# A two-layer sequence model on one core: 36 pipeline turns written out in place of a loop over pairs of turns

### Which function is being tuned?

```python
x = hidden                                    # [32, 512, 256]
x = x + global_latent_attn(rmsnorm(x, norm1_w), ...)   # 16 heads, causal
x = x + local_gqa_attn(rmsnorm(x, norm2_w), ...)       # 16 heads, causal, window 64
# ternary-weight layer on a Hadamard-turned, 4-bit quantized input (the gate)
xq = _quantize_activations(x @ H); gate = einsum('bsi,oi->bso', xq, wq)
# linear recurrence over the tokens, complex diagonal state
h = diag_lambda * h + bu_t;  s = einsum('bth,dh->btd', hs, C).real + inputs * D_skip
# top-1 routing to 8 experts, capacity 1.25 * tokens / 8
h = relu(einsum('ecd,edf->ecf', ein, W1)); eout = einsum('ecf,efd->ecd', h, W2)
```

### Which lines change?

All turns are emitted by one Python loop with an integer t. There is no hardware loop around them any more, every wait has a constant target and every address a constant offset. The order inside a turn and the number of turns are as before.

```diff
@@ def pipeline(eng, ...):
                 weave(*[stage(t + off, (b + off) % 2) for off, stage in stages if runs(t, off)], *more)
-            for t in range(-2, 2):
-                turn(t, t % 2)
-            with eng.Fori(1, NSEQ // 2 - 1) as i:
-                turn(i * 2, 0)
-                turn(i * 2 + 1, 1)
-            for t in range(NSEQ - 2, NSEQ + TURNS_AFTER):
+            for t in range(-2, NSEQ + TURNS_AFTER):
                 turn(t, t % 2)
```

### Where does the old version spend its time?

How to read it: one execution, slowest core, us unless ns; L and a number is a source line. 1 busy time by engine, 2 the same in 40 slices (tenths; PEclk the granted TensorE clock), 3 DMA queues, 4 the chain that set the end, 5 groups by cost and what they waited for, 6 DMA issues and landing times. The chain is left out here.

```text
span 4974.6 us, 82268 instructions
## 1 busy us (share of the span) xinstructions
PE 4247.7 (85%) x25352; PEld 2455.7 (49%) x25352; DVE 3064.8 (62%) x5652; ACT 2320.2 (47%) x5098; POOL 2277.2 (46%) x2578
## 2 busy tenths in 40 slices
PE   5888888888888888888888888888777999999997
PEld 3444444444444444444444444444444666666665
DVE  6577676766667676767666676767654443443333
ACT  4655454545555554545455455545421333333333
POOL 2445444544444444544444444444543545545554
PEclk8899888998989898989898898889888999999999
DMA  9100000000000000000000000100003445444442
GB/s 311 52 26 27 23 22 23 22 24 31 22 23 28 25 23 24 26 23 22 23 31 23 23 23 23 31 23 24 21 22 112 138 124 143 120 121 117 125 131 72
DMA packets 238021, 279.53 MB, mean 56 GB/s; under 512 B 33549, under 2 KB 216911, under 8 KB 237520
## 3 DMA queue, kind: packets, MB, share of 16 engines
q1 hardware_dynamic: 202192, 197.48, 13.1%
q0 software_dynamic: 35328, 75.89, 5.8%
HBM read 167.43 MB, written 126.75 MB: 59 GB/s over the span
## 5 line engine op out<-in xcount | busy, mean ns | idle before, releaser
L1233 ACT ACTIVATE probs_all<-score 128x384 f32<-128x384 f32 (+2 forms) x2560 | 1112.4, 503 | 1087.4 <-PE score L943 1085.2
L771 POOL TENSOR_SCALAR_AFFINE_SELECT probs_all<-probs_all 128x512 f32<-128x512 f32 x1024 | 731.2, 714 | 1879.5 <-ACT probs_all L1233 1820.5
L970 PE MATMUL work<-probs_all,v_sb 128*32 128x192 f32 (+4 forms) x8192 | 685.6, 404 | 111.2 <-issue 93.5
L943 PE MATMUL score<-qT,kT 64*128 64x384 f16 (+2 forms) x2560 | 572.1, 363 | 222.6 <-ACT probs_all L1233 215.4
L943 PEld LDWEIGHTS score<-qT,kT 64*128 64x128 f16 x2560 | 160.2, 94 | 731.2 <-ACT probs_all L1233 369.8
L895 PE MATMUL work<-wo,attnT 128*128 128x256 f32 x1024 | 301.8, 447 | 106.5 <-DVE attnT L1533 106.5
L778 POOL TENSOR_SCALAR_AFFINE_SELECT probs_all<-probs_all 128x512 f32<-128x512 f32 (+1 forms) x512 | 344.3, 672 | 66.2
L970 PEld LDWEIGHTS work<-probs_all,v_sb 128*32 128x32 f32 x8192 | 169.0, 112 | 338.2 <-issue 273.3
L1055 PE MATMUL work<-zT,bT 128*128 128x512 f32 x512 | 278.8, 683 | 53.4 <-DVE xT L1573 52.9
L895 PEld LDWEIGHTS work<-wo,attnT 128*128 128x128 f32 x1024 | 216.0, 222 | 165.4 <-issue 121.5
L1146 PE MATMUL work<-qx,probs_all 128*128 128x256 f32 x1280 | 281.4, 380 | 4.9 <-DVE probs_all L1863 2.9
(11 more groups left out here) (262 smaller groups left out, 8271.0 us busy)
## 6 DMA issues: line engine op xcount, KB each, us to landing
slots<-zeros SPq DMA_DIRECT2D x72, 520.0 KB, 9.1
x_in<-in_x SPq DMA_DIRECT2D x32, 512.0 KB, 4.3
x<-in_x SPq DMA_DIRECT2D x32, 512.0 KB, 3.8
kept_x<-x SPq DMA_DIRECT2D x32, 512.0 KB, 2.9
kept_s<-s_out SPq DMA_DIRECT2D x32, 512.0 KB, 3.1
xn<-slots SPq DMA_DIRECT2D x20, 520.0 KB, 4.0
qk<-slots SPq DMA_DIRECT2D x20, 520.0 KB, 4.0
qT<-in_W SPq DMA_DIRECT2D x8, 1024.0 KB
```

What stands on the lines that cost most here:

```text
L771: tri = pool.affine_select(out=pr[:, :, 0:P], in_=pr[:, :, 0:P], compare_op=ALU.is_ge, fill=0.0, base=0, pattern=[[0, GH], [1, P]], channe ...
L943: mm(score[c % 3][:, 0:heads * w].rearrange("p (h w) -> p h w", h=heads), kT[kind][rows_, kb, g // 2, :], qT[kind][rows_, at:at + heads, k ...
L970: last = mm(bank(name)[32 * j:32 * j + 32, kb * P:kb * P + w], v_sb[2 if kind else b][:, kb, 2 * (g // 2) + j % 2, :], pr[:, j, :], start= ...
L1233: f(pr[:, h0:h0 + 2 * heads - 1:2, :], score[chunk % 3][:, 0:heads * w].rearrange("p (h w) -> p h w", h=heads), ACT.Exp, scale=HD ** -0.5) ...
```

### What were the times without the change?

| What | Before |
|---|---|
| time, median of 3 | 4973.46 us |
| time of the profiled execution | 4976.68 us |
| its span | 4974.6 us |
| instructions in the profile | 82268 |
| PE busy | 4247.7 us (85%) |
| DVE / ACT / POOL busy | 3064.8 / 2320.2 / 2277.2 us |
| DMA queues q8 and q14, kind instruction | 4.11 MB in 251 packets and 2.05 MB in 250 packets |

### What was expected?

PE was taken to set the pace, with about 10 us lost per jump. Between sums of 130 and 142 us, 138 us were taken off 4973.5 us, giving 4835 us, between 4820 and 4860 us.

### Did it help?

Change in run time: -2.8%.

The kernel with all turns written out takes 4833.78 us (median of 4 runs, 4831.72 to 4837.02), against 4973.03 us before (4 runs): a ratio of 0.9716, 95% interval 0.9703 to 0.9730, or 139.3 us less.

A forecast was written before the change was run, and what follows sets the result against it.

The forecast's parts named there:

- PE's idle time ahead of the first value matmuls of a turn: After each jump back, PE stands idle on the path that sets the end: 93.5 us in 26 gaps, 7.2 us per jump.
- PE is busy about nine tenths of a turn: In the turns, PE sets the pace, busy about nine tenths of a turn, and the other engines wait for it.
- both terms of the sum: Per jump of about 10 us: 7.2 us of PE idle gaps, and the remaining 3 us matmuls at the lower clock.
- Each engine stops at its own jump: At the loop's jump back, the gaps were read as each engine fetching its code anew; 7.2 us per jump on PE.
- the constant waits bring nothing by themselves: In the written-out turns, waits with constant targets were claimed to give no gain of their own.
- two sums: Over 26 turns: 142 us less at 109.54 us each, or 130 us less at 10 us for each of 13 jumps.
- The way to the other side: Straight code comes in no faster than after a jump: 28 turns pay 10 us each, 5115 us; chance of slower 0.02.

### Why was the prediction right, and where a step of it was off?

**The main cause.** The loop's jump back to its head was the main cost. A turn is measured here from its store of the x1 rows to the next turn's, and 26 turns, with 13 of the jumps among them, lie between the stores of turns 3 and 29. In the kernel before, a turn with a jump took 119.83 us on average and one without 110.20 us, so each jump cost 9.6 us, and 13 x 9.6 = 125 us of the 140.2 us by which these 26 turns became shorter. The cost follows the number of jumps: with seven passes of four turns, 6 jumps were left, their turns took 119.81 us against 110.47 us for the others, and the kernel took 4921.67 us; with two passes of fourteen, one was left, its turn took 118.76 us against 110.32 us, and the kernel took 4866.08 us.

**Where in the turn it sits: right.** The forecast read PE's idle time ahead of the first value matmuls of a turn as the path. PE stood there for 7.2 us per jump before (93.5 us in 26 gaps), and after the change it does not; its idle time ahead of all value matmuls fell from 111.2 to 14.1 us over the whole kernel. Its remark that PE is busy about nine tenths of a turn was too high: 94.13 of 110.20 us without a jump and 98.33 of 119.83 us with one are 85% and 82%. That PE sets the pace across the jump is shown all the same, by the runs with single engines written out below.

**How a jump's cost is made up: both terms of the sum were off, and they cancelled.** The forecast took the whole gap of 7.2 us as lost and about 3 us more for matmuls at the lower clock. Per turn, a jump made PE's idle time only 5.4 us longer (21.50 against 16.07 us): 1.8 us of the gap came back as shorter waits elsewhere in the turn. The same 662 matmuls kept PE busy 4.2 us longer (98.33 against 94.13 us), at a granted clock of 0.871 over the turn against 0.921. Together that is 9.6 us, near the 10 us of the forecast.

**Each engine stops at its own jump: supported, and the stops hide one another.** With PE alone written out the kernel fell by 82.4 us (4976.24 to 4893.81 us), with all engines but PE by nothing that is clear of the noise (4970.31 us, ratio 0.9991, interval 0.9982 to 1.0001), with PE and ACT by 130.3 us (4975.90 to 4845.59 us), and with all of them by 139.3 us. The surcharge of a jump on its turn was 9.6 us in the kernel before, 9.4 us with all but PE written out, 2.7 us with PE written out, and 0.9 us with PE and ACT. So PE's stop covered the others'. Once it was gone, ACT's showed: it was idle for 2.8 us ahead of its first exponentials after each jump (36.5 us in 13 gaps), and PE's next scores waited for it. At the first seam that gap was 2.79 us, against 1.03 us of idle time at the same place in the written-out kernel, so the jump's part of it was about 1.8 us. With PE and ACT written out, DVE and POOL showed gaps that were 1.6 us longer than without a jump (3.48 against 1.85 us, and 2.64 against 1.03 us), and 13 x 0.9 = 12 us of jump cost remained.

That the stops are the fetching of code is supported by the DMA queues, with 9 instruction packets in the 20 us around a jump against 3 around the seam inside a pass and 2 with all turns written out. No run isolated the fetch from the jump. The Trainium skill, "Advanced Engine Details and Errata", section "Control Flow Timing", puts a compare-and-branch at about 108 ns. The stops measured here, 1.6 to 7.2 us, are far above that, and so are not the branch instruction's own time.

**The step that was off: "the constant waits bring nothing by themselves".** In the kernel before, a semaphore's target is computed in the loop from the loop's register; in the one after it is a constant. Turns in that loop without any jump took 110.20 us, against 109.62 us written out: 26 x 0.58 = 15 us of the gain. With two passes of fourteen turns, one jump was left and 81992 instructions against 71467. Its 26 turns took 26.7 us more than the written-out ones, of which the jump explains 8.4 us. Most of this second cost is again matmul time: PE is busy for 94.13 us per turn in the loop and for 93.69 us written out, at a granted clock of 0.921 and 0.927. It is tied to the loops of PE and ACT: the turns without a jump took 110.47 us with PE alone written out, 110.01 us with all but PE, and 109.57 us with PE and ACT, where DVE, POOL and SyncE still ran the loop with computed targets. Each of these means is from one execution, whose single turns differ by 1 to 3 us. So the loop costs something besides its jumps; that the computed targets are the reason is not shown, as no run kept the loop and made the targets constant.

**The sum, and some luck in it.** The forecast had two sums, 130 us (10 us for each of 13 jumps) and 142 us (all 26 turns at 109.54 us, the length of one turn without a jump), and took 138 us between them, without a cause for the difference. The average turn without a jump had been 110.20 us, and the written-out turns came to 109.62 us, by chance nearly the one that was read. So the second sum contained the second cost without naming it. That 138 us were forecast and 139.3 us measured (4833.78 us against 4835) is closer than the terms deserve.

**The way to the other side.** Straight code that comes in no faster than after a jump would have made every turn about 120 us. The written-out turns are 109.62 us on average, and the longest of the 26 is 111.25 us: no stop of that kind shows in straight code.

### What carries over to other kernels?

Measure the same event once per iteration and compare iterations with and without the jump back. The difference times the number of jumps was most of what unrolling gave here (125 of 140 us), and a few larger bodies in place of one written-out program get part of it. Do it for all engines that are coupled, or at least for the one on the critical path and the one that feeds it; unrolling all engines but the one on the path gained nothing clear of the noise here. Take the average of the jump-free iterations, not one of them, and look at the instruction count of what was built before trusting that an experiment contains what it should.

### What did the runs show of the hardware?

- A taken jump to the head of the body of two turns (2648 matmuls and weight loads on PE) stopped PE for 6.7 to 7.2 us in two gaps, of about 5 and 2 us. ACT, DVE and POOL showed 2.6 to 3.4 us of idle time in one gap, where 1.0 to 1.9 us are there without a jump, so 1.6 to 1.8 us more. PE's stop did not grow with a body of 4 or 14 turns in place of 2 (7.0 and 6.9 us).
- The instruction packets of q8 follow PE's code (251 before, 208 with PE alone written out, 251 with all but PE), those of q14 the other engines' (250 before, 207 with PE and ACT written out, 135 with all but PE or with all). A packet is 16.4 KB on q8 (4.11 MB in 251) and 8.2 KB on q14 (2.05 MB in 250).
- Turns with the same instructions in one execution come in different lengths, mostly about 109.2 us and at times 111 us, which differ in the granted clock of two stretches (0.86 against 0.69, and 1.00 against 0.86).
